# Last two graph layers: untouched sources as multiples of one stored row

### What is the reference?

```python
edge_index = jnp.stack([src, dst])
x = _layernorm(x + _L0_gnn_ref(x, L0_gnn_W1, ..., edge_index, 16), axis=-1)      # edge MLP
x = _layernorm(x + _L1_gnn_ref(x, L1_gnn_W, ..., edge_attr_3, edge_index), axis=-1)  # GAT
x = _layernorm(x + _L2_gnn_ref(x, L2_gnn_Wv, ..., src, dst), axis=-1)            # scalar attention
x = _layernorm(x + _L3_gnn_ref(x, edge_index, ...), axis=-1)                     # GCN
```

### What was edited?

Scalars alpha, beta and gamma per node for each of two layers are replaced by one scale per node and layer. GAT scores adds the centred bias row to each normalised source row (VectorE) and stores the result as `u_src`, which the two later stages load in place of `x_src`. Scalar scores stores loaded and overlaid rows as they are; the scale goes into VectorE's score product and into the attention weight. ScalarE has no part in that stage any more, and the separate buffer for the scaled rows is gone, so a slot is freed by its store. The GCN stage scales the row once, on ScalarE, which now waits on `agg_done` where VectorE's second pass did.

```diff
--- before.py
+++ after.py
@@ -163,6 +163,7 @@
         m.node_map = dram("node_map", [MAP_COLS * P, 1], I32)
         m.x_src = dram("x_src", [EPAD, FEAT])
         m.h_src = dram("h_src", [EPAD, FEAT])
+        m.u_src = dram("u_src", [EPAD, FEAT])
         m.x2_src = dram("x2_src", [EPAD, FEAT])
         m.state = [None] + [dram(f"state{i}", [EPAD, FEAT]) for i in (1, 2, 3)]
         m.res3 = dram("res3", [EPAD, FEAT])
@@ -191,7 +192,7 @@
         m.row_stat = sb("row_stat", [P, 3, TILES])
         m.touched = sb("touched", [P, TILES])
         m.untouched = sb("untouched", [P, TILES])
-        m.affine = sb("affine", [P, 2, 3, TILES])
+        m.scale2, m.scale3 = sb("scale2", [P, TILES]), sb("scale3", [P, TILES])
 
         m.score = sb("score", [P, TILES, HEADS])
         m.q_src = sb("q_src", [P, TILES])
@@ -1181,8 +1182,8 @@
 
     names = ["idx_staged", "bn_done", "seen", "root_done", "recip_done", "scal_done", "put_done", "x1_done", "tr_done", "evac_done",
              "prod_done", "enc_done", "h_done", "mul_done", "red_done", "score_done", "dve_chain", "aff_ask", "aff_root",
-             "flags_done", "ones_done", "enc_ready"]
-    rings = ["src_in", "dst_in", "edge_in", "h_out"]
+             "flags_done", "ones_done", "enc_ready", "u_done"]
+    rings = ["src_in", "dst_in", "edge_in", "h_out", "u_out"]
     ctx, s = phase(nc, "gat_scores", names, rings, [("x_in", UNROLL)])
     with ctx:
         def sb(name, shape, dt=F32):
@@ -1192,7 +1193,8 @@
         edge = sb("edge", [EDGE_FEAT + 1, RING, P])
         stats, mom, junk = sb("stats", [P, 2, 6]), sb("mom", [P, RING, 3]), sb("junk", [P, 2, FEAT])
         root, rstd, scal = sb("root", [P, RING, 1]), sb("rstd", [P, RING, 1]), sb("scal", [P, RING, 2])
-        x1, xT = sb("x1", [P, 2, FEAT]), sb("xT", [P, 2, 2 * FEAT])
+        x1, xT, ub = sb("x1", [P, 2, FEAT]), sb("xT", [P, 2, 2 * FEAT]), sb("u", [P, RING, FEAT])
+        gains = sb("gains", [P, 3, TILES])
         enc, prod, h = sb("enc", [P, 2, WIDE]), sb("prod", [P, 2, WIDE]), sb("h", [P, RING, WIDE])
         red, both = sb("red", [P, 2, HEADS]), sb("both", [P, 2, HEADS])
         root_all, tmp = sb("root_all", [P, TILES]), sb("tmp", [P, 4, TILES])
@@ -1213,11 +1215,15 @@
                         frm = d.edge_attr_T[:, k.t * P:k.t * P + P] if isinstance(k.t, int) else \
                             d.edge_attr_T[:, bass.ds(k.t * P, P)]
                         sp.dma_start(edge[0:EDGE_FEAT, k.slot, :], frm).then_inc(s.edge_in[k.slot], 16)
+                    if k := tile_at(g, u, 10):
+                        hold(sp, s.u_done, k.t + 1)
+                        sp.dma_start(tile_rows(m.u_src, k.t), ub[:, k.slot, :]).then_inc(s.u_out[k.slot], 16)
                     if k := tile_at(g, u, 12):
                         hold(sp, s.h_done, k.t + 1)
                         sp.dma_start(tile_rows(m.h_src, k.t), h[:, k.slot, 0:FEAT]).then_inc(s.h_out[k.slot], 16)
                 run_steps(sp, step, 12)
                 for slot in range(RING):
+                    sp.wait_ge(s.u_out[slot], 16 * (TILES // RING))
                     sp.wait_ge(s.h_out[slot], 16 * (TILES // RING))
 
             @block.gpsimd
@@ -1257,6 +1263,7 @@
                     if k := tile_at(g, u, 7):
                         act.wait_ge(s.scal_done, k.t + 1)
                         wait(act, s.tr_done, k.t - 1)
+                        wait(act, s.u_done, k.t - 1)
                         act.activation(x1[:, k.pair, :], xs[:, k.body_slot, :], ACT.Identity, bias=scal[:, k.slot, 1:2],
                                        scale=scal[:, k.slot, 0:1]).then_inc(s.x1_done, 1)
                     if k := tile_at(g, u, 5):
@@ -1313,6 +1320,10 @@
                         dve.tensor_tensor(both[:, k.pair, :], prod[:, k.pair, FEAT:WIDE], h[:, k.slot, FEAT:WIDE], ALU.add)
                         dve.tensor_reduce(red[:, k.pair, :], prod[:, k.pair, 0:FEAT].rearrange("p (h d) -> p h d", h=HEADS),
                                           AX.X, ALU.add).then_inc(s.red_done, 1)
+                    if k := tile_at(g, u, 8):
+                        dve.wait_ge(s.x1_done, k.t + 1)
+                        wait(dve, s.u_out[k.slot], 16 * k.turn)
+                        dve.tensor_tensor(ub[:, k.slot, :], x1[:, k.pair, :], m.bias_mid[:], ALU.add).then_inc(s.u_done, 1)
                     if k := tile_at(g, u, 6):
 
                         dve.wait_ge(s.root_done, k.t + 1)
@@ -1352,16 +1363,13 @@
                 dve.sem_inc(s.aff_ask, 1)
                 link = Chain(dve, s.dve_chain, 0)
                 tm = [tmp[:, j, :] for j in range(4)]
-                second, third = ([m.affine[:, i, j, :] for j in range(3)] for i in range(2))
+                second = [gains[:, j, :] for j in range(3)]
                 for part in affine_scalars(s, m, P, 0, *(m.row_stat[:, j, :] for j in range(3)), root_all[:], second, tm):
                     part(dve, link)
-                for j in range(3):
-                    ins = dve.tensor_tensor(third[j], second[j], tm[1], ALU.mult)
-                link(ins)
-                for part in (*second, *third):
-                    ins = dve.tensor_tensor(part, part, m.untouched[:], ALU.mult)
-                link(ins)
-                for part in (second[0], third[0]):
+                dve.tensor_tensor(m.scale3[:], second[1], tm[1], ALU.mult)
+                link(dve.tensor_tensor(m.scale2[:], second[1], m.untouched[:], ALU.mult))
+                link(dve.tensor_tensor(m.scale3[:], m.scale3[:], m.untouched[:], ALU.mult))
+                for part in (m.scale2[:], m.scale3[:]):
                     dve.tensor_tensor(part, part, m.touched[:], ALU.add)
 
 
@@ -1483,7 +1491,7 @@
                 link(dve.reciprocal(spread[:], spread[:]))
                 dve.tensor_tensor(score[:], score[:], spread[:], ALU.mult).then_inc(s.weights_done, 1)
                 dve.wait_ge(s.in_cols, 1)
-                dve.tensor_copy(m.attn2[:], m.bank[2][:, 0:TILES])
+                dve.tensor_tensor(m.attn2[:], m.bank[2][:, 0:TILES], m.scale2[:], ALU.mult)
 
 
 def select(dve, m, s, key, same, cont, k, weight=None):
@@ -1626,7 +1634,7 @@
 def load_sources(sp, m, s, xs, free, k):
 
     hold(sp, free, k.t - (RING - 1))
-    sp.dma_start(xs[:, k.slot, :], tile_rows(m.x_src, k.t)).then_inc(s.x_in[k.slot], 16)
+    sp.dma_start(xs[:, k.slot, :], tile_rows(m.u_src, k.t)).then_inc(s.x_in[k.slot], 16)
 
 
 def stage_indices(pool, s, staged, source, done, k):
@@ -1654,23 +1662,22 @@
 
 def scalar_scores(nc, d, m):
 
-    ctx, s = phase(nc, "scalar_scores", ["idx_staged", "scaled", "x2_done", "q_done"], ["x_in", "src_in", "x2_out"])
+    ctx, s = phase(nc, "scalar_scores", ["idx_staged", "q_done"], ["x_in", "src_in", "x2_out"])
     with ctx:
         def sb(name, shape, dt=F32):
             return ctx.enter_context(nc.sbuf_tensor("ss_" + name, shape, dt))
-        idx, xs = sb("idx", [P, UNROLL], I32), sb("xs", [P, RING, FEAT])
-        ax, x2, junk = sb("ax", [P, 2, FEAT]), sb("x2", [P, RING, FEAT]), sb("junk", [P, 2, FEAT])
-        alpha, beta, gamma = (m.affine[:, 0, j, :] for j in range(3))
+        idx, xs, junk = sb("idx", [P, UNROLL], I32), sb("xs", [P, RING, FEAT]), sb("junk", [P, 2, FEAT])
         with nc.Block() as block:
             @block.sync
             def _(sp):
                 def step(g, u):
                     if k := tile_at(g, u, 0):
-                        load_sources(sp, m, s, xs, s.scaled, k)
-                    if k := tile_at(g, u, 8):
-                        hold(sp, s.x2_done, k.t + 1)
-                        sp.dma_start(tile_rows(m.x2_src, k.t), x2[:, k.slot, :]).then_inc(s.x2_out[k.slot], 16)
-                run_steps(sp, step, 8)
+                        hold(sp, s.x2_out[k.slot], 16 * k.turn)
+                        load_sources(sp, m, s, xs, s.q_done, k)
+                    if k := tile_at(g, u, 4):
+                        hold(sp, s.src_in[k.slot], 16 * (k.turn + 1))
+                        sp.dma_start(tile_rows(m.x2_src, k.t), xs[:, k.slot, :]).then_inc(s.x2_out[k.slot], 16)
+                run_steps(sp, step, 4)
                 for slot in range(RING):
                     sp.wait_ge(s.x2_out[slot], 16 * (TILES // RING))
 
@@ -1681,29 +1688,15 @@
                         overlay(pool, m, s, xs, idx, m.state[2], k)
                 run_steps(pool, step, 2)
 
-            @block.scalar
-            def _(act):
-                def step(g, u):
-                    if k := tile_at(g, u, 6):
-                        act.wait_ge(s.src_in[k.slot], 16 * (k.turn + 1))
-                        wait(act, s.x2_done, k.t - 1)
-                        act.activation(ax[:, k.pair, :], xs[:, k.slot, :], ACT.Identity, bias=col(gamma, k.t),
-                                       scale=col(alpha, k.t)).then_inc(s.scaled, 1)
-                run_steps(act, step, 6)
-
             @block.vector
             def _(dve):
                 def step(g, u):
-                    if k := tile_at(g, u, 7):
```

(27 more changed lines are left out.)

### Where does the old version spend its time?

The page is one execution under the profiler, slowest core; times in us unless marked ns, Lnnn a source line. Parts: engine busy times, 40 slices in busy tenths (PEclk is TensorE's granted clock), DMA queues, the critical chain, the costliest instruction groups (busy, mean ns, idle before and its releaser), DMA issues. The chain is left out here.

```text
span 4508.7 us, 104448 instructions
## 1 busy us (share of the span) xinstructions
PE 3458.2 (77%) x19069; PEld 2820.2 (63%) x19069; DVE 3456.0 (77%) x13837; ACT 2063.0 (46%) x4704; POOL 2503.5 (56%) x3714
## 2 busy tenths in 40 slices
PE   3999999999867777759999946997002777677776
PEld 2988888888755555546777734775002666566665
DVE  4888888888756666647777778998666999887777
ACT  0444444444434444435666623555443555544444
POOL 2766666666465555547666612333773333477776
PEclk7999999999989989978999977998556999899888
DMA  2565444343323333324444414776775888766675
GB/s 69 107 106 103 105 98 105 101 107 106 113 91 139 140 129 138 140 101 138 145 145 145 145 44 151 243 238 201 212 209 155 260 262 263 241 193 203 200 211 165
DMA packets 573562, 695.28 MB, mean 154 GB/s; under 512 B 95655, under 2 KB 509243, under 8 KB 573273
## 3 DMA queue, kind: packets, MB, share of 16 engines
q1 hardware_dynamic: 438424, 518.68, 36.8%
q0 software_dynamic: 78400, 122.53, 12.5%
q10 hardware_dynamic: 56448, 51.41, 3.3%
HBM read 492.74 MB, written 257.12 MB: 166 GB/s over the span
## 5 line engine op out<-in xcount | busy, mean ns | idle before, releaser
L1107 PE MATMUL bank<-w_res,main_xT 128*128 128x256 f32 x1560 | 450.4, 422 | 176.3 <-ACT main_yrows L1059 171.5
L721 PE MATMUL bank<-w,mlp_x_high 128*128 128x512 f32 x1568 | 510.6, 407 | 0.0
L1107 PEld LDWEIGHTS bank<-w_res,main_xT 128*128 128x128 f32 x1560 | 297.5, 212 | 250.1 <-ACT main_yrows L1059 168.1
L1895 PE MATMUL bank<-w_gcn,gn_aggT 128*128 128x256 f32 x784 | 240.1, 434 | 145.1 <-DVE gn_y L1932 144.5
L1749 POOL TENSOR_TENSOR sc_res<-sc_rows,bl_all 128x256 f32<-128x256 f32 x196 | 148.0, 755 | 338.9 <-ACT sc_rows L629 338.9
L1553 POOL TENSOR_TENSOR gc_msg<-gc_h,score 128x256 f32<-128x256 f32 x196 | 121.2, 618 | 381.9 <-PE bank L1594 242.3
L721 PEld LDWEIGHTS bank<-w,mlp_x_high 128*128 128x128 f32 x1568 | 281.2, 189 | 53.6
L721 PE MATMUL bank<-w,mlp_a_high 128*128 128x256 f32 x1568 | 309.3, 294 | 2.1 <-DVE mlp_a_low L790 2.1
L721 PE MATMUL bank<-w,mlp_x_low 128*128 128x512 f32 x784 | 310.9, 397 | 0.0
L1168 DVE BATCH_NORM_STATS2 main_y_stats<-bank 128x6 f32<-128x256 f32 x390 | 148.1, 421 | 202.3 <-PE bank L1108 200.8
L968 POOL DMA_INDIRECT main_pos<-node_map,main_stage x195 | 200.0, 1026 | 150.2 <-POOL main_stage L965 118.3
(11 more groups left out here) (441 smaller groups left out, 11578.4 us busy)
## 6 DMA issues: line engine op xcount, KB each, us to landing
main_xin<-x SPq DMA_DIRECT2D x65, 768.0 KB
out<-main_yrows SPq DMA_DIRECT2D x65, 768.0 KB
x_src<-mlp_xs SPq DMA_DIRECT2D x196, 128.0 KB
state<-mlp_rows SPq DMA_DIRECT2D x196, 128.0 KB
gs_xs<-x_src SPq DMA_DIRECT2D x196, 128.0 KB, 2.1
h_src<-gs_h SPq DMA_DIRECT2D x196, 128.0 KB
gc_h<-h_src SPq DMA_DIRECT2D x196, 128.0 KB
gc_own<-state SPq DMA_DIRECT2D x196, 128.0 KB
```

Of the source, the lines that this page charges most:

```text
L721: ins = pe.matmul(out_ap, a, b, start=c == 0 and j == 0, stop=c == len(high) - 1 and j == 2)
L1107: pe.matmul(to, xT[:, k.body_slot, w, c, :], m.w_res[:, c, :], start=c == 0, stop=False)
L1895: ins = pe.matmul(p_out[k.pair][:, 0:FEAT], aggT[:, k.pair, c, :], m.w_gcn[:, c, :], start=c == 0, stop=c == FC - 1)
```

### What were the times without the change?

| | |
|---|---|
| time, median of 3 | 4505.13 us (4504.14 to 4509.19) |
| profiled execution, its own time | 4510.43 us |
| span of its profile | 4508.7 us |
| PE busy | 3458.2 us (77%) |
| DVE busy | 3456.0 us (77%) |
| ACT busy | 2063.0 us (46%) |
| POOL busy | 2503.5 us (56%) |
| mean granted TensorE clock | 0.901 of full speed |

### Did it help?

Change in run time: +2.2%.

The kernel with the change takes 4607.58 us (median of 4, 4598.37 to 4614.9), against 4507.16 us for the kernel before on the same chip: a ratio of 1.0218, 95% interval 1.0193 to 1.0244. The profile's span grew by 101 us, from 4508.7 to 4609.7 us.

What follows compares the result with a forecast made beforehand. It took GpSimd to pace scalar scores before the change, then SyncE's ordered waits to slow them, with TensorE bounding GAT scores and GpSimd GCN. Sum: 4505 + 60 + 3 - 6 - 2 = 4560 us, range 4500 to 4605.

Steps and rivals of the forecast that it cites:

- The change acts in three stages: Whole kernel: only GAT scores, scalar scores and GCN, 196 tiles each, were taken to change; the GAT sum got no term.
- Scalar scores, forecast +60 us: Scalar scores: SyncE's in-order wait leaves 5 tiles, not 7, for load, gather and landing; 50 to 90 us more, 60 taken.
- 9.4 us: Scalar scores: time per slot from load issue to gather landing, out of 10.2 us; expected to shrink to, say, 8.3 us.
- GAT scores, forecast +3 us: GAT scores: an added VectorE add of 0.43 us, a store and a wait; VectorE stays below TensorE, plus 3 us.
- GCN, forecast -6 us: GCN stage: loses a VectorE pass of about 0.48 us, but GpSimd's two indirect transfers a tile pace it; minus 6 us.
- Scalar operations at the end of GAT scores, forecast -2 us: End of GAT scores: fewer scalar operations there, minus 2 us.

### Why was the prediction wrong in size?

The direction held: I forecast slower, 4560 us with a range of 4500 to 4605 us, and the kernel took 4607.6 us, 100.4 us above the 4507.2 us of the kernel before where I had given 55 us. The range missed by 3 us. The sum had its largest term wrong and the true one left out, so that the direction came out is mostly luck: 85.3 of the 100 us come from a stage that the sum did not have, and without that stall the change costs 11.6 us.

**Main cause.** VectorE's loop in the GAT sum, which the diff does not touch, moved by 71 instructions in VectorE's stream, because GAT scores ahead of it got new instructions. Since then the instructions are fetched anew at each of the loop's 11 jumps back: the queue that brings instructions moved 47 packets in 320 us of that stage, against 7 before. VectorE, which was busy for 319.8 of 320 us there before the change, loses 85.3 / 11 = 7.8 us each time. The stage went from 368.1 to 453.4 us, 85.3 of the 100 us. It is shown from both sides. The kernel before, with nothing but 71 idle instructions ahead of that loop, took 4585.8 us and its GAT sum 449.7 us. The whole change with 16 such instructions took 4516.6 us, with the GAT sum at 368.0 us. 8 instructions did the same (4516.5 us, GAT sum 368.0 us), and 128 brought the stall back (4596.5 us, GAT sum 447.5 us); these two were executed once each.

**The step that failed: "The change acts in three stages".** I summed over the stages whose lines the diff edits and put the GAT sum, which lies between them, at nothing; it measured +85.3 us. The trace before had a sign of the mechanism: in the GCN stage VectorE idled on "issue" (a wait for nothing that the profile shows) for 46.7 us, 13 times, and the instruction queue moved 66 packets there, against 8 in the GAT sum. That one loop fetched and another did not could have been seen. The rule by which 71 instructions turn the GAT sum into one that fetches was only worked out once both traces were there.

**Scalar scores, forecast +60 us, measured +18.5 us.** The mechanism was right and its size was not. The forecast said that SyncE, working in order, waits for the gather of tile t-4 before it may issue the load of tile t+1, so that five tiles in place of seven cover a load and its gather. The trace after shows that wait, 56.9 us of 260 us. With the store issued by ScalarE instead, the stage took 288.8 us, against 299.1 to 303.1 us in five kernels with the store on SyncE, and 284.2 and 287.1 us in two without the change. The 2 to 5 us that this leaves were not traced. What was mis-sized is the time from a load's issue to the landing of its gather. I read 9.4 us from how long a slot took to go round and allowed 1.1 us of it to shrink. The stage after ran at 260 us for 167 gathers, 1.56 us a tile, so five tiles hold load, gather and landing in at most 5 x 1.56 = 7.8 us. The transfers themselves are shorter still: in that trace a load landed 2.6 us after its issue and a gather 3.1 us after its own (medians). So at least 1.6 us of the 9.4 us was waiting that could shrink. That it was a loaded tile waiting for its turn on GpSimd is argued and not shown; it fits that GpSimd waited for loads for only 9.4 of 260 us before the change.

**GAT scores, forecast +3 us, measured +5.8 us** (602.2 to 605.3 us in the six kernels with the change, 598.0 and 594.6 us in the two without). The new add took 0.42 us, near the 0.43 us that I had put in, and VectorE's busy time rose from 387 to 417 of 500 us, below TensorE's. TensorE was busy for 493 us in place of 500. VectorE's loop, now 348 instructions in place of 320, fetches too: the instruction queue moved 61 packets in that stretch against 5. The profile has VectorE waiting for ScalarE at one instruction 11 times, 36.1 us in all, but these waits follow the jumps back, after which VectorE's stream has no record for 3.3 us (median). No run took those fetches away, so that they make the rest of the 5.8 us is argued and not shown.

**GCN, forecast -6 us, measured -10.4 us.** A VectorE pass that is off the pace gives little, as forecast, but the 6 us had no working, and the rows that I named for GpSimd's pace show it busy for 290 of 400 us, less than VectorE's 306. Two runs bear on why. The kernel before with its loops moved by 71 instructions lost the GCN loop's 46 us of fetch stalls and the stage stayed at 558.8 us, against 559.5. Seven buffers for the scaled rows in place of two removed ScalarE's 179 us of waiting for TensorE and the stage stayed (552.5 us against 550.0). GpSimd with two indirect transfers a tile is a pace that would fit both, which no run tested; which part of the lighter work gave the 10 us was not tried either.

**Scalar operations at the end of GAT scores, forecast -2 us.** The stretch from the last start in GAT scores to the first in the GAT sum went from 120.4 to 118.1 us.

Without the stall (16 instructions ahead of the loop), the change costs 4516.6 - 4505.0 = 11.6 us. The four terms measured, +5.8 + 18.5 - 10.4 - 2.3, add up to the same, which is closer than executions that differ by several us warrant. With the store of scalar scores issued by ScalarE as well, the kernel took 4495.4 us, 9.6 us less than the kernel before.

### What carries over to other kernels?

Before judging a change, compare the stages it does not touch: if one of them moved, look for idle time on "issue" that comes once per turn of a loop, and at the packets of the instruction queue. Where a loop that is a stage's bottleneck shows it, a few idle instructions ahead of the loop (8 or 16 here; 128 changed nothing) tell in one run whether its place is the cause, and the change can then be judged without it. And when a slot's time is read as latency, part of it may be waiting that a shorter pipeline takes away first: here 9.4 us had to fit into 7.8 us, and did.

### What did the runs show of the hardware?

A jump back of VectorE's loop in the GAT sum cost 7.2 to 7.8 us in three kernels when the loop had to be fetched again, mostly as two idle stretches of about 5 us and 2 us, and nothing when it did not. The loop had 263 instructions in all cases. In the kernel with the change, shifts of 0, 8, 16 and 128 instructions gave 453.4, 368.0, 368.0 and 447.5 us.

The packets of the instruction queue hold 2.51 MB / 307 = 8.2 KB. The Trainium skill, page "Runtime: NRT & Kernel Launch", section "Instruction fetch mechanics", gives blocks of 16 KiB or 256 instructions, from which 64 bytes an instruction and 128 instructions a packet can be worked out as an estimate; that a shift by exactly 128 restored the stall agrees with the 128. A rule for VectorE's loops can be fitted. Its instructions are counted in the traces, each loop once, and laid in blocks of 128 from a common offset, which is itself fitted:

| VectorE's loop | instructions | starts in its block at | blocks touched | fetched at each turn |
|---|---|---|---|---|
| edge MLP | 348 | 88 | 4 | yes |
| GAT scores, before | 320 | 26 | 3 | no |
| GAT scores, after | 348 | 59 | 4 | yes |
| GAT sum, before | 263 | 52 | 3 | no |
| GAT sum, after | 263 | 123 | 4 | yes |
| GCN, before | 307 | 101 | 4 | yes |
| GCN, before, moved by 71 | 307 | 44 | 3 | no |

A count can be off by an instruction or two, as some records are missing. VectorE's other loops, of 252 instructions or fewer, touch three blocks at most and showed no such idle time. The rule was fitted after the result; it then foretold the shifts by 8 (place 3, no stall) and by 128 (place 123, stall). Why four blocks are one too many is open.

The same section says that a taken branch whose target lies outside the window of instructions held on the chip forces a fetch before execution goes on. The trace agrees, at 7.2 to 7.8 us a turn in the GAT sum. With the section's blocks of 256 instructions a shift by 128 would have ended the stall of a loop of 263; here it restored it, and the measurement decides.

Whether the stall costs time depends on the stage. In the GAT sum, where VectorE was busy all the time, it cost its full length; in the GCN stage VectorE's 46.7 us of it were worth under 1 us.

TensorE's granted clock in the GAT sum was 1.00 before, the level of 2.4 GHz, and a mean of 0.86 after, when TensorE was busy for only 329 of 410 us because VectorE stood still. With the shift by 16 instructions it was 1.00 again, so the clock followed the stalls and did not cause them.
